# Packing the narrow products of an RWKV mixer into two halves of the TensorE array

### What does this kernel compute?

```python
xx = x + b_a * miu_x
h = tanh(xx @ A).reshape(5, B * T, 32)
miu = einsum('smk,skc->smc', h, Bp).reshape(5, B, T, C) + lam
x5 = x[None] + b_a[None] * miu
w_in, k_in, v_in, r_in, g_in = x5
w = td_miu + tanh(w_in @ tdA) @ tdB          # tdA: 256 x 64, tdB: 64 x 256
k = k_in @ Wk.T * exp(minimum(w, 0.0))
v = v_in @ Wv.T
r = r_in @ Wr.T
g = tanh(g_in @ Wg1) @ Wg2                   # Wg1: 256 x 160, Wg2: 160 x 256
y = wkv6(r, k, v, w, u)                      # a recurrence over the 512 tokens
# group norm of y, then (yn * g) @ Wo.T
```

### What does the change do?

The 512 tokens of each narrow product are split into two halves of 256. For tdA and the last 32 columns of Wg1, the two halves run on the left and the right 64 columns of the array and land on the lower and upper 64 partitions of one bank (the 32 columns are padded with zeros to 64). For tdB and the last 32 rows of Wg2, the two halves of the tokens stand on the lower and the upper 64 partitions, so they run on the two row halves of the array and go to two banks: a bank now holds both channel halves of 256 tokens, where it held one channel half of 512 tokens. ScalarE's evictions follow that layout: the two tanh become 128 x 256 in place of 64 x 512 and 32 x 512, and the exponential becomes four of 128 x 256 in place of two of 128 x 512. The first 128 rows of Wg2 are still a full-array product, now in four matmuls of 256 columns in place of two of 512.

The core of the diff (left out: the larger tiles, two more loads of tdB and Wg2, and the memsets of the padding):

```diff
+            def project_narrow(row, job, w, s, lo):
+
+                pj.wait_free(pe, row, job)
+                for c in range(CT):
+                    for g in range(2):
+                        last = nc.tensor.matmul(pj.tile(job)[HD * g:HD * g + HD, 0:T // 2], w[:, c, lo:lo + HD],
+                                                x5[:, X5_SLOT[s], c, g * (T // 2):(g + 1) * (T // 2)],
+                                                start=(c == 0), stop=(c == CT - 1), skip_group_check=True)
                 pj.fill(last, job)
...
-                    project(cur, "tdA", tdA, S_W, 0, WR)
+                    project_narrow(cur, "tdA", tdA, S_W, 0)
...
                     pj.wait_drained(pe, cur, "tdA")
-                    for c in range(CT):
-                        pj.wait_free(pe, cur, f"tdB{c}")
-                        pj.fill(nc.tensor.matmul(pj.tile(f"tdB{c}")[:, :], tdB[:, c * P:(c + 1) * P], tw[:, :],
-                                                 start=True, stop=True), f"tdB{c}")
+                    for g in range(2):
+                        pj.wait_free(pe, cur, f"tdB{g}")
+                    last = [None, None]
+                    for c in range(CT):
+                        for g in range(2):
+                            rows = slice(WR * g, WR * g + WR)
+                            last[g] = nc.tensor.matmul(pj.tile(f"tdB{g}")[:, c * (T // 2):(c + 1) * (T // 2)],
+                                                       tdB[rows, c * P:(c + 1) * P], tw[rows, :], start=(c == 0), stop=True,
+                                                       skip_group_check=True)
+                    for g in range(2):
+                        pj.fill(last[g], f"tdB{g}")
...
                     pj.wait_drained(pe, mid, "G1b")
-                    for c in range(CT):
-                        lv.wait_free(pe, mid, f"G2{c}")
-                        nc.tensor.matmul(lv.tile(f"G2{c}")[:, :], Wg2[:, c * P:(c + 1) * P], tg[:, mid.odd, :],
-                                         start=True, stop=False)
-                        lv.fill(nc.tensor.matmul(lv.tile(f"G2{c}")[:, :], Wg2b[:, c * P:(c + 1) * P],
-                                                 tgb[:, mid.odd, :], start=False, stop=True), f"G2{c}")
+                    for g in range(2):
+                        lv.wait_free(pe, mid, f"G2{g}")
+                    for c in range(CT):
+                        for g in range(2):
+                            nc.tensor.matmul(lv.tile(f"G2{g}")[:, c * (T // 2):(c + 1) * (T // 2)], Wg2[:, c * P:(c + 1) * P],
+                                             tg[:, mid.odd, g * (T // 2):(g + 1) * (T // 2)], start=(c == 0), stop=False,
+                                             skip_group_check=True)
+                    last = [None, None]
+                    for c in range(CT):
+                        for g in range(2):
+                            rows = slice(HD * g, HD * g + HD)
+                            last[g] = nc.tensor.matmul(lv.tile(f"G2{g}")[:, c * (T // 2):(c + 1) * (T // 2)],
+                                                       Wg2b[rows, c * P:(c + 1) * P], tgb[rows, mid.odd, :], start=False,
+                                                       stop=True, skip_group_check=True)
+                    for g in range(2):
+                        lv.fill(last[g], f"G2{g}")
...
-                    project(cur, "G1b", Wg1, S_G, P, GR)
+                    project_narrow(cur, "G1b", Wg1, S_G, P)
...
-                    for c in range(CT):
-                        pj.wait_filled(act, cur, f"tdB{c}")
-                        pj.drain(nc.scalar.activation(d[:, cur.odd, c, :], pj.tile(f"tdB{c}")[:, :], ACT.Exp,
-                                                      bias=col[:, TDMIU, c:c + 1]), f"tdB{c}")
+                    for g in range(2):
+                        pj.wait_filled(act, cur, f"tdB{g}")
+                        for c in range(CT):
+                            last = nc.scalar.activation(d[:, cur.odd, c, g * (T // 2):(g + 1) * (T // 2)],
+                                                        pj.tile(f"tdB{g}")[:, c * (T // 2):(c + 1) * (T // 2)], ACT.Exp,
+                                                        bias=col[:, TDMIU, c:c + 1])
+                        pj.drain(last, f"tdB{g}")
```

More of the change, by code:

```diff
@@ L483, in mixer @@
         tdA = sb("tdA", [P, CT, WR])
-        tdB = sb("tdB", [WR, C])
+        tdB = sb("tdB", [P, C])
         Wk = sb("Wk", [P, CT, C])
@@ L488, in mixer @@
         Wo = sb("Wo", [P, CT, C])
-        Wg1 = sb("Wg1", [P, CT, GR])
+        Wg1 = sb("Wg1", [P, CT, P + HD])
         Wg2 = sb("Wg2", [P, C])
-        Wg2b = sb("Wg2b", [GR - P, C])
+        Wg2b = sb("Wg2b", [P, C])
         Rw = sb("Rw", [P, CT, E])
@@ L510, in mixer @@
         x5 = sb("x5", [P, 3, CT, T])
-        tw = sb("tw", [WR, T])
+        tw = sb("tw", [P, T // 2])
         d = sb("d", [P, 2, CT, T])
@@ L517, in mixer @@
         tg = sb("tg", [P, 2, T])
-        tgb = sb("tgb", [GR - P, 2, T])
+        tgb = sb("tgb", [P, 2, T // 2])
         full = {L: sb(f"full{L}", [P, CT, T // L]) for L in (2, 4, 8, 16, 32, 64, 128)}
@@ L579, in _ @@
         def _(sp):
-            loads = [(tdA[:, :, :], ins["tdA"].rearrange("(c p) n -> p c n", p=P)), (tdB[:, :], ins["tdB"]),
+            loads = [(tdA[:, :, :], ins["tdA"].rearrange("(c p) n -> p c n", p=P)),
+                     (tdB[0:WR, :], ins["tdB"]), (tdB[WR:P, :], ins["tdB"]),
                      (Wk[:, :, :], ins["WkT"].rearrange("(c p) n -> p c n", p=P)),
@@ L584, in _ @@
                      (Wo[:, :, :], ins["WoT"].rearrange("(c p) n -> p c n", p=P)),
-                     (Wg1[:, :, :], ins["Wg1"].rearrange("(c p) n -> p c n", p=P)),
-                     (Wg2[:, :], ins["Wg2"][0:P, :]), (Wg2b[:, :], ins["Wg2"][P:GR, :]),
+                     (Wg1[:, :, 0:GR], ins["Wg1"].rearrange("(c p) n -> p c n", p=P)),
+                     (Wg2[:, :], ins["Wg2"][0:P, :]), (Wg2b[0:GR - P, :], ins["Wg2"][P:GR, :]),
+                     (Wg2b[HD:HD + GR - P, :], ins["Wg2"][P:GR, :]),
                      (Rw[:, :, :], ins["RwT"].rearrange("(c p) n -> p c n", p=P)),
@@ L634, in _ @@
                 sp.wait_ge(tbl_out[k].sem, 16 * (NB // 2))
-        n_weights = 22
+        n_weights = 24
         @block.tensor
@@ L661, in project @@
                                             start=(c == 0), stop=(c == CT - 1))
+                pj.fill(last, job)
+            def project_narrow(row, job, w, s, lo):
[5 more added lines that the diff above has]
+                                                start=(c == 0), stop=(c == CT - 1), skip_group_check=True)
                 pj.fill(last, job)
@@ L890, in _ @@
             nc.vector.memset(xh[:, 0:2, :], 0.0)
+            nc.vector.memset(Wg1[:, :, GR:P + HD], 0.0)
+            nc.vector.memset(Wg2b[32:64, :], 0.0)
+            nc.vector.memset(Wg2b[96:P, :], 0.0)
             nc.vector.memset(sel[:, :, :], 0.0)
@@ L1015, in step @@
                     lv.wait_filled(dve, cur, "KT1", back=2)
+                    for g in range(2):
+                        pj.wait_drained(dve, cur, f"tdB{g}")
                     for c in range(CT):
-                        pj.wait_drained(dve, cur, f"tdB{c}")
                         pj.wait_filled(dve, cur, f"K{c}")
@@ L1218, in step @@
                     pj.wait_filled(act, cur, "tdA")
-                    pj.drain(nc.scalar.activation(tw[:, :], pj.tile("tdA")[0:WR, :], ACT.Tanh), "tdA")
+                    pj.drain(nc.scalar.activation(tw[:, :], pj.tile("tdA")[:, 0:T // 2], ACT.Tanh), "tdA")
                     need(act, upd_done, cur, 1, back=2)
-                    for c in range(CT):
-                        pj.wait_filled(act, cur, f"tdB{c}")
-                        pj.drain(nc.scalar.activation(d[:, cur.odd, c, :], pj.tile(f"tdB{c}")[:, :], ACT.Exp,
-                                                      bias=col[:, TDMIU, c:c + 1]), f"tdB{c}")
+                    for g in range(2):
+                        pj.wait_filled(act, cur, f"tdB{g}")
[4 more added lines that the diff above has]
+                        pj.drain(last, f"tdB{g}")
                     lv.wait_filled(act, cur, "Y1", back=2)
@@ L1245, in step @@
                     need(act, gn_done, mid, back=2)
-                    for c in range(CT):
-                        lv.wait_filled(act, mid, f"G2{c}")
-                        lv.drain(nc.scalar.activation(gT[:, mid.odd, c, :], lv.tile(f"G2{c}")[:, :], ACT.Copy), f"G2{c}")
+                    for g in range(2):
+                        lv.wait_filled(act, mid, f"G2{g}")
+                        lv.drain(nc.scalar.activation(gT[:, mid.odd, :, g * (T // 2):(g + 1) * (T // 2)],
+                                                      lv.tile(f"G2{g}")[:, :].rearrange("p (c t) -> p c t", c=CT), ACT.Copy),
+                                 f"G2{g}")
                 if cur:
@@ L1271, in step @@
                     pj.wait_filled(act, cur, "G1b")
```

(2 more changed lines are left out.)

### What does the profiler show before the change?

The page is one execution under the profiler, slowest core; times in us unless marked ns, Lnnn a source line. Parts: engine busy times, 40 slices in busy tenths (PEclk is TensorE's granted clock), DMA queues, the critical chain, the costliest instruction groups (busy, mean ns, idle before and its releaser), DMA issues. The chain is left out here.

```text
span 3547.8 us, 89495 instructions
## 1 busy us (share of the span) xinstructions
PE 2933.6 (83%) x36676; PEld 2063.0 (58%) x36676; DVE 2231.6 (63%) x4335; ACT 1031.9 (29%) x1891; POOL 1395.2 (39%) x1064
## 2 busy tenths in 40 slices
PE   4657899898899899899898989984116999999998
PEld 3553555554555555555555555553115888888887
DVE  4554575665565565575565565664755777877875
ACT  3651424333323322332332432432001221221221
POOL 2433334333333333433433343331004565566564
PEclk7888999998999998999998998985557999999999
DMA  4652111211211211111121121113044354354353
GB/s 141 202 178 61 62 48 41 76 47 42 76 42 48 76 42 48 61 56 48 53 64 48 41 76 45 44 57 50 0 15 130 85 124 102 85 119 105 86 116 49
DMA packets 237584, 256.17 MB, mean 72 GB/s; under 512 B 47392, under 2 KB 203440, under 8 KB 237136
## 3 DMA queue, kind: packets, MB, share of 16 engines
q1 hardware_dynamic: 208592, 199.68, 19.0%
q0 software_dynamic: 28672, 51.46, 7.4%
HBM read 154.43 MB, written 96.67 MB: 71 GB/s over the span
## 5 line engine op out<-in xcount | busy, mean ns | idle before, releaser
L1135 POOL TENSOR_TENSOR x<-tt,hpm 128x512 f32<-128x512 f32 x320 | 385.7, 1226 | 611.2 <-DVE tt L922 595.4
L678 PE MATMUL lv<-RF,KG 64*32 64x64 f32 (+1 forms) x20480 | 275.8, 209 | 134.0 <-issue 91.3
L678 PEld LDWEIGHTS lv<-RF,KG 64*32 64x32 f32 x20480 | 246.3, 114 | 211.9 <-issue 205.9
L1763 ACT ACTIVATE logits<-xb,b 128x512 f32<-128x512 f32 x256 | 167.5, 686 | 645.4 <-PE xb L1622 506.8
L131 POOL TENSOR_TENSOR w_low<-w,w_high 128x2048 fp32r<-128x2048 f32 x32 | 156.3, 4883 | 476.5 <-DVE w_high L127 476.5
L922 DVE SCALAR_TENSOR_TENSOR tt<-pj,col,bam 128x512 f32<-128x512 f32 x320 | 233.5, 746 | 96.8 <-PE pj L651 45.4
L1639 PE MATMUL xb<-w_high,h_high 128*128 128x256 f32 x1024 | 292.4, 286 | 0.0
L1639 PE MATMUL xb<-w_high,h_low 128*128 128x256 f32 x1024 | 289.9, 283 | 0.0
L1639 PE MATMUL xb<-w_low,h_high 128*128 128x256 f32 x1024 | 289.9, 283 | 0.0
L651 PE MATMUL pj<-hs,BpP 128*128 128x512 f32 x512 | 255.8, 623 | 16.4 <-ACT hs L1209 16.2
L1622 PE MATMUL xb<-x_high,w_high 128*128 128x512 f32 x512 | 211.5, 413 | 40.9 <-DVE x_low L131 32.7
(11 more groups left out here) (236 smaller groups left out, 6168.1 us busy)
## 6 DMA issues: line engine op xcount, KB each, us to landing
scratch_table<-tbl SPq DMA_DIRECT2D x32, 544.0 KB, 4.3
x<-in_x_dram SPq DMA_DIRECT2D x32, 512.0 KB, 3.6
scratch_hT<-hp SPq DMA_DIRECT2D x32, 512.0 KB, 2.8
hpm<-scratch_hT SPq DMA_DIRECT2D x32, 512.0 KB, 5.6
xm_in<-in_x_dram SPq DMA_DIRECT2D x32, 512.0 KB, 6.1
mb<-scratch_mod SPq DMA_DIRECT2D x32, 512.0 KB, 5.4
out_dram<-xm SPq DMA_DIRECT2D x32, 512.0 KB, 4.4
scratch_table<-mb SPq DMA_DIRECT2D x32, 512.0 KB, 5.8
```

What stands on the lines that cost most here:

```text
L678: last = nc.tensor.matmul(lv.tile(f"{job}{o}")[32 * q:32 * q + 32, at:at + wide], KG[rows, row.odd, c, t0:t0 + 32], R, start=True, stop=True)
L1135: nc.gpsimd.tensor_tensor(x5[:, slot, c, :], tt[:, (2 * s + c) % T_RING, :], hp[:, row.odd, c, 1:T + 1], ALU.add).then_inc(x5_done.sem, 1)
L1763: xb.drain(nc.scalar.activation(h_raw[:, f // 2 % 2, f % 2, :], xb.tile(f"H{g}{f}")[:, 0:TB], ACT.Gelu, bias=b1[:, mid.odd, f:f + 1]), f"H ...
```

### How fast was the old version?

| what | value |
|---|---|
| time, median of 3 runs | 3562.85 us (3552.46 to 3565.39) |
| the profiled execution: its own time | 3549.62 us |
| the profiled execution: span | 3547.8 us |
| TensorE matmul (PE) busy | 2933.6 us, 83% of the span |
| VectorE (DVE) busy | 2231.6 us, 63% |
| GpSimd (POOL) busy | 1395.2 us, 39% |
| ScalarE (ACT) busy | 1031.9 us, 29% |
| granted TensorE clock, mean | 0.89 |

### Did it help?

The kernel now needs 4.1% less time.

| | before | after |
|---|---|---|
| time, median | 3564.12 us (3552.46 to 3566.46) | 3415.65 us (3412.21 to 3422.56) |
| runs | 4 | 4 |
| ratio | | 0.9592, 95% interval 0.9566 to 0.9618 |
| profiled execution: span | 3547.8 us | 3420.8 us |

The kernel is 4.1% faster, by 148 us in the medians. The two profiled executions, one of each, lie 127 us apart.

What follows compares the result with a forecast made beforehand. TensorE was taken to set the mixer's pace: 4.6 us freed a step, 147 us in 32 steps, less about 30%, leaves about 105 us, so 3458 us, range 3385 to 3540 us.

Steps and rivals of the forecast that it cites:

- TensorE sets the pace of the mixer: In the mixer TensorE is busy 718 of 800 us, so time taken from it should largely come off the step.
- The four products cost 9.2 us a step: Per mixer step tdA 2.0, tdB 3.04, Wg2's last rows 2.24, Wg1's last columns 1.9 us; halves at once free 4.6 us.
- Column halves overlap as their neighbours do: On TensorE's array, 16 column-half matmuls take 1.97 us against 3.8 at the 512-column pace; row halves had no such row.
- About 30% is to be taken off: Off the 147 us for uncovered VectorE waits, doubled matmuls and weight loads, and overlap short of two; leaves about 105 us.
- The clock can move it either way: tdB and what follows run at a granted 0.69; fuller array use may lift that, more idle time may lower it.
- row halves one after the other, 3590 us: tdB and Wg2 gain nothing, column halves' freed time becomes waits, then lower clock, some 1 us more a step; slower: chance 0.08.

### Why was the prediction right, and which term was off?

The main cause of the outcome: the four narrow products run as two halves of the tokens at the same time, each takes about half of TensorE's time (9.33 to 4.84 us a step, which is one sequence of 512 tokens; 4.48 us less), and TensorE is what the step waits for, so the time came off the step (66.98 to 62.51 us; all means are over 29 of the 32 steps). With the same cut into halves but one half after the other the kernel took 3556 us, as before; with the packed products made twice, 3585 us; as changed, 3416 us.

- *TensorE sets the pace of the mixer, so time taken from it comes off the step.* Right. Over 29 steps its busy time fell by 4.70 us a step and its idle time rose by 0.23 us.
- *The four products cost 9.2 us a step, and halves at once free 4.6 us, 147 us in 32 steps.* Right as a sum: 9.33 us by the trace, 4.48 us freed, 143 us in 32 steps. That it is so close is partly luck, since it was read from one step: tdA took 2.80 us a step over 29 steps where 2.0 us had been set, and tdB 2.38 us where 3.04 us had been set. By product the freed time is 1.41 us for tdA, 1.15 for tdB, 1.11 for the rows of Wg2 and 0.82 for the columns of Wg1.
- *Column halves overlap as their neighbours do; row halves over all 128 columns had no row to show it.* Both overlap. Four matmuls of 256 columns with 64 rows each took 1.13 us where two of 512 columns had taken 2.24 us. The Trainium skill, page "TensorEngine Tiling (Array Packing)", section "Theoretical Speedup", gives up to 2 for a dimension of at most 64, and the trace agrees with 1.98 for this product.
- *About 30% is to be taken off for waits on VectorE's levels, more matmuls and loads, and imperfect overlap, which leaves 105 us and 3458 us.* This is the term that was off: the 42 us taken off are just the distance to the 3416 us measured. But the waits were not imagined. Waits on VectorE's levels rose from 33.5 to 43.0 us in 29 steps, and one was new, 15.7 us of the full gate product for a bank that ScalarE had to drain; all waits that the profile gives to another engine rose by 0.93 us a step, 30 us in 32 steps. They do not show in the outcome because two things that had no term in the sum went the other way: waits called issue, for which the profile shows no releaser, fell from 98.5 to 75.6 us (0.79 us a step), and the two full products K and R, which the change did not touch, took 1.27 us a step less. So idle time grew by 0.23 us a step in all. Twice the number of matmuls left the whole time as it was when the halves ran one after the other (ratio 0.9989), though there the waits called issue were shorter too (72.9 us).
- *The clock can move it either way.* It did both, and what is left is small beside 148 us. K and R gained 1.27 us a step; products at the start of the step lost part of that, 0.61 us in one group alone. K gained as much with the halves one after the other, so its part is not the packing's. When the freed TensorE time was filled with repeated products, K and R stayed as fast and the whole kernel was still slower than before. So the clock does not carry the gain.
- *On the other side: row halves one after the other, 3590 us.* Did not happen, as the 1.13 us show.

What the prediction left out is as large as its discount: the place of TensorE's instructions. Instructions come in blocks of 256, and TensorE waits at the end of a block where a run of short products reaches it too early. The change adds 40 instructions to a step, which moves the ends of the blocks to other products. With tdA and tdB alone packed the kernel took 3552.5 us, hardly less than before, because TensorE waited longer at such ends (162.0 us of waits called issue in 29 steps); with 104 semaphore increments on TensorE ahead of the loop, which move its block ends, and nothing else it took 3468.8 us. The whole change with 152 such increments, which put its block ends where the waits were long, took 3465.4 in place of 3415.7 us.

The place that the change happened to land in was a good one, and that is luck: the waits at block ends took 5.3 us in two steps before and 2.6 us after. So how much of the 148 us is the packing by itself is known only in part. At the same place in the code, the kernel with the halves one after the other is 140 us slower than the change, but in that kernel the full and the narrow product with Wg2 take turns and are slower for it, as is R. The kernel before, uncut, was not run at the place of the change. At the bad place the whole change was still some 93 us faster than the kernel before.

That the waits at the block ends are waits for the instructions themselves is borne out by the packets of the instruction queue: of 400 waits called issue in the traces of the kernel before, the change and the six variants 396 ended 1.0 to 2.1 us after a packet of 16,384 bytes, one block, had landed. Why most block ends show no wait, and some among short products neither, was not followed.

### What carries over to other kernels?

Where TensorE is what a stretch waits for (here it was busy 90% of the mixer's steps) and a product uses at most half of the array's rows or columns, cut its moving side in two, put the halves on the two halves of the array, and take half of its time as a first estimate of what is won. Then look for the waits on other engines that the shorter products uncover. Before a small gain or loss is put down to an edit, count the instructions from the loop's branch to the "issue" waits: where they stand multiples of 256 apart, shift the loop by idle instructions ahead of it and compare the variants at equal places, since the shift alone was worth 50 to 84 us here.

### What did the runs show of the hardware?

- TensorE waited 0.7 to 5.7 us in the middle of runs of small products (weights of 64 x 32, 32 or 64 columns), at instruction counts that are the same modulo 256 in all turns of a kernel's loop. The levels with 32 columns issue 128 weight loads and 128 matmuls in about 1.35 us, which is one block. The waits stand in these levels, some at a tdA product right behind one, and a single one of 2.2 us at a tdB product; none of that length stood among the other wide products.
- Behind the loop's taken branch TensorE waited 2.0 to 3.0 us in each of the 96 turns of the loop that were traced, 12 in each of eight kernels (before, the change and six variants).
- Matmuls of 256 columns that take turns between 128 and 32 rows started 0.63 us apart; in a run with 128 rows throughout they started 0.47 us apart.
- The place of TensorE's code changed the time by 2.4% with tdA and tdB packed (3552.5 to 3468.8 us) and by 1.5% with all packed (3415.7 to 3465.4 us).
- R's products ran in part at the lower clock (1.2 in place of 2.4 GHz) without any idle time of TensorE ahead of them: before, they followed products with 32 of 128 rows that take turns with full ones, at 694 ns a record; behind products that fill both row halves, in a run of their own, they took 605 ns. It was so in all eight kernels, four of each kind (685 to 756 ns, and 605 ns); one more product of 32 rows stands ahead of R in each. What of the two brings it, the filled rows or the end of the turns, no run tells. Before, the stretch with the gate products and the first mixing product, and the one with R behind it, busy throughout, read so (stretch, length, PE busy, granted clock, DMA share, GB/s):

```profile
1200.00:1208.00 8.00, 8.00 (x82) 1.00 0.01 1
1208.00:1214.00 6.00, 6.00 (x17) 0.72 0.00 0
```

The mean granted clock went down to 0.72 in a stretch in which TensorE was busy all the time.
